# An audio tower on one core: every table of slots laid out anew

## The chip, the cores and the metric

The kernel runs on one core of one Trainium2 chip. The metric is the device time of a whole run in microseconds (us), the median of several runs. The engines are TensorE (PE in the profile, its weight loads PEld), VectorE (DVE), ScalarE (ACT), GpSimd (POOL) and SyncE (SP), which here issues every transfer (DMA).

## The reference

An input of 32 rows of 80,000 samples is cut into 626 overlapping frames of 256, each windowed and multiplied by a 256x128 cosine matrix. So each of 32 batches is h, 626 rows of 128. Then, per batch:

```
x1   = layernorm(h)
q,k,v = heads(x1)                    # 4 heads of 32
local = softmax(keep the 5 largest scores of each row) @ v @ Wo1 + bo1
q,k,v = heads(local)
glob  = softmax(all scores) @ v @ Wo2 + bo2
h2    = h + layernorm(x1 + glob) * gamma + beta
xa    = layernorm(layernorm(h2)) * g + b  -> @ attn_w + attn_b + residual
y     = gelu(xa @ fc1[e] + b1[e]) @ fc2[e] + b2[e]      # expert e fixed by position
out   = h2 + gelu(y @ next_w + next_b)
```

All is float32. The router's logits are computed in the reference and not used.

## The kernel before

The batches are taken through a software pipeline. Iteration j has two phases, X and Y, of 40 slots each (`SLOTS`), and works on up to seven batches at once: in the tables an entry `("up", -3, 0)` in slot 18 of X means part 0 of unit `up` of batch j-3. Nothing is scheduled at run time. The class `Plan` (lines 68 to 254) holds tables, and every engine walks the same slots and issues, in that order, what its own tables name. So the tables set the order of instructions on each engine's queue, and semaphores do the rest. A slot has no length of its own: it only orders.

The pieces of work:

- Scores (`score`, L579 to L591, table `S_AT`, one row per phase): for attention 1 in X and 2 in Y, 20 tiles (5 tiles of rows x 4 heads), each two matmuls into one of two banks. VectorE takes from each the 8 largest (attention 1, MAX8, L823) or the largest (attention 2, L826). Below, S1.k and S2.k are scores of the first and the second attention.
- Limits (`limits`, L828, in `JOBS`): per row a number to subtract before the exponential. `rows1` and `rows2` (L656) turn them into rows, ScalarE copies them to `limit_row`, and SP sends them into the stack (`send_limits`, L509), part 0 for 512 columns and part 1 for 114.
- Stacks: q and k are split into two float32r parts, `hi` by ScalarE (L754) and `lo` by VectorE (L913). When all four `lo` of an attention are there (`split`), SP sends them with 12 transfers (`send_stack`, L498) into one of two buffers of `stack1` or `stack2`. The first score waits for all 12.
- Transposed tiles (`turn`, L593, table `T_AT`): 25 per batch and attention, here T1.i for attention 1 and T2.i for attention 2, into a ring of three PSUM banks (`ring`) that they share with all units. ScalarE takes the exponential of each into `prob` (L735). T.0 waits for part 0 of the limits and T.20 for part 1.
- Masks (`mask`, L868, table `M_AT`, attention 1 only): VectorE drops what lies below the fifth.
- Product blocks (`values`, L610, table `V_AT`, here V1.b and V2.b): 15 per batch and attention, 8 or 16 matmuls for the values and as many for the sums. When the 5 blocks of a chunk are done, ScalarE copies the sums out (`copy_out`, L739, `O_AT`), VectorE takes reciprocals (`I_AT`) and multiplies (`D_AT`).
- Units (`UNITS`): all matmuls with weights. `mdct` makes h, `turn` transposes x1, `q1`, `k1`, `v1`, `q2`, `k2`, `v2`, `wo2`, `turn_n`, `mix`, `up`, `down`, `next` follow the reference.
- GpSimd does the layer norms and the sums around them (`front`, `residual`, `post`, `biased`, `final`), in a fixed order per iteration.
- SP's order per iteration is written out (L517 to L554) and isn't in the tables: limits 2 part 1, the spill read and written, stack 2 of batch j-1, limits 1 part 0, the output, stack 1 of batch j+1, limits 1 part 1, the expert's weights, limits 2 part 0, the next input.

In one slot PE does first its scores, then transposed tiles, then units, then product blocks. ScalarE does jobs, copies out, exponents, then units; VectorE maxima, jobs, masks and divisions, then `lo`. An instruction of a ring bank waits until the bank's user three places before is taken (L390 to L398), for q and k also until its `lo` is made:

```python
            if n >= BANKS:
                engine.wait_ge(ring_free, n - BANKS + 1)
                name, j, part = plan.order[n - BANKS]
                if name[0] in "qk":

                    a, w = int(name[-1]) - 1, int(name[0] == "k")
                    engine.wait_ge(split[a], 4 * j + qk_order(a, w, part))
```

## Time and profile before

| | |
|---|---|
| median of 3 runs | 2678.99 us (2678.97 to 2684.26) |
| profiled execution, its own time | 2688.49 us |
| its span, first to last instruction | 2686.7 us |
| PE busy | 2537.0 us, 94% of the span |
| DVE, ACT, POOL busy | 2087.9, 1633.6, 1229.8 us (78%, 61%, 46%) |
| weight loads (PEld) busy | 1914.0 us, 71% |
| mean granted clock of TensorE | 0.968 of full speed |
| transfers | 222.28 MB on SP's queue, 33.5% of 16 engines' time |

All times below are of the profiled execution, in us from the start of its span. A row of an engine in order of time gives start, duration, engine, line of the kernel, operation, output and inputs, shapes and count; in brackets the idle time of the engine before it and what ended it. Consecutive equal instructions are merged. Float32 matmuls appear as two instructions each, float32r ones as one. The chain of waits gives, followed back from the end of a stretch, what the last work waited for.

### The profile page before, as it was taken

What the parts mean: (1) busy time and instruction counts of PE and PEld (TensorE: products, weight loads), DVE (VectorE), ACT (ScalarE), POOL (GpSimd) and SP (SyncE); (2) the same over time, 40 slices, a digit from 0 to 9 for tenths busy, and PEclk for the clock granted to TensorE, in tenths of its full rate; (3) what the DMA queues carried; (4) which work ended last, traced back from release to release, by engine and by line L of the source; (5) the groups of instructions that cost most, each with busy time, mean ns of one, the idle gap of its engine ahead of it and who ended that gap; (6) DMA issues with size and microseconds to landing.
All of it is one profiled execution on the core that took longest, in us unless ns stands there. A gap on an engine that the chain in (4) does not pass through costs nothing.

```text
span 2686.7 us, 68481 instructions
## 1 busy us (share of the span) xinstructions
PE 2537.0 (94%) x26322; PEld 1914.0 (71%) x26322; DVE 2087.9 (78%) x3794; ACT 1633.6 (61%) x3134; POOL 1229.8 (46%) x2060
## 2 busy tenths in 40 slices
PE   5799999999999999999999999999999999999975
PEld 4466777777777777777777777777777777777653
DVE  3688888788878878888888888887888888888630
ACT  1355666666666666666666666666666666666643
POOL 3115444455544445545444554543555444454433
PEclk6799999999999999999999999999999999999987
DMA  3323332433343233234334423433332342333121
GB/s 85 76 73 66 92 99 69 103 94 84 84 97 89 77 99 100 75 85 105 82 84 101 97 75 85 105 87 79 95 97 75 91 103 71 96 90 83 44 51 33
DMA packets 111250, 226.66 MB, mean 84 GB/s; under 512 B 18832, under 2 KB 38864, under 8 KB 110928
## 3 DMA queue, kind: packets, MB, share of 16 engines
q1 hardware_dynamic: 110928, 222.28, 33.5%
q8 instruction: 212, 3.47, 0.6%
q14 instruction: 110, 0.90, 0.1%
HBM read 49.22 MB, written 31.23 MB: 30 GB/s over the span
## 4 chain that ended last, share of the span: by engine, by line
PE 58%; DVE 16%; SPq 9%; DMA 8%; POOL 4%; issue 3%; ACT 2%; POOLq 0%; ACTq 0%; DVEq 0%
PE ring L606 11%; PE product L626 10%; PE product L630 9%; SPq L504 8%; PE scores L590 7%; DVE most L826 6%; PE ring L693 5%; PE scores L591 5%; DVE prob L873 4%; PE ring L668 3%; DVE parts L913 2%; PE ring L646 2%; POOL hh L1010 2%; PE ring L676 2%; DMA stack1b<-limit_row 2%
## 5 line engine op out<-in xcount | busy, mean ns | idle before, releaser
L735 ACT ACTIVATE prob<-ring 128x512 f32<-128x512 f32 (+3 forms) x1600 | 872.1, 589 | 432.0 <-PE ring L606 271.9
L823 DVE MAX8 top<-scores 128x8 f32<-128x626 f32 (+1 forms) x640 | 503.2, 806 | 167.9 <-PE scores L591 166.5
L826 DVE TENSOR_REDUCE most<-scores 128x1 f32<-128x626 f32 (+1 forms) x640 | 493.8, 798 | 102.8 <-PE scores L591 102.2
L626 PE MATMUL product<-prob,val 128*32 128x256 f32 (+1 forms) x7680 | 532.8, 349 | 1.2 <-ACT stage L745 0.8
L630 PE MATMUL product<-prob,ones 128*32 128x256 f32 (+1 forms) x7680 | 521.2, 343 | 0.0
L873 DVE SCALAR_TENSOR_TENSOR prob<-prob 128x1024 f32<-128x1024 f32 (+3 forms) x480 | 485.5, 1023 | 39.0 <-ACT prob L735 38.4
L885 DVE RECIPROCAL stage<-stage 128x128 f32<-128x128 f32 (+1 forms) x320 | 284.3, 913 | 118.5 <-ACT stage L745 118.5
L1046 POOL TENSOR_TENSOR gz<-gz,h_old 128x640 f32<-128x640 f32 x32 | 53.0, 1655 | 666.7 <-ACT gz L766 666.7
L630 PEld LDWEIGHTS product<-prob,ones 128*32 128x32 f32 (+1 forms) x7680 | 241.3, 111 | 114.5 <-issue 6.8
L626 PEld LDWEIGHTS product<-prob,val 128*32 128x32 f32 (+1 forms) x7680 | 204.1, 110 | 135.7 <-issue 21.8
L745 ACT COPY stage<-product 128x512 f32<-128x512 f32 (+1 forms) x192 | 97.9, 510 | 228.9 <-PE product L630 228.9
L606 PE MATMUL ring<-stack1a 104*128 104x256 f32 (+3 forms) x960 | 168.3, 298 | 17.2 <-DVE parts L913 8.1
L606 PE MATMUL ring<-stack1b 104*128 104x256 f32 (+3 forms) x960 | 165.1, 294 | 14.5 <-DVE parts L913 6.8
L961 POOL TENSOR_TENSOR part<-stat 128x5 f32<-128x5 f32 x96 | 67.3, 701 | 230.6 <-DVE stat L902 230.6
L693 PE MATMUL ring<-xaT,expert 128*128 128x242 f32 (+1 forms) x512 | 168.5, 443 | 0.7 <-ACT xaT L757 0.7
L606 PEld LDWEIGHTS ring<-stack1a 104*128 104x128 f32 (+1 forms) x960 | 134.2, 193 | 49.1 <-DMA stack1a<-limit_row 10.9
L606 PEld LDWEIGHTS ring<-stack1b 104*128 104x128 f32 (+1 forms) x960 | 132.1, 190 | 44.7 <-DMA stack1b<-limit_row 10.1
L606 PE MATMUL ring<-stack2b 104*128 104x256 f32 (+3 forms) x960 | 154.9, 287 | 7.0 <-DMA stack2b<-limit_row 6.2
L606 PE MATMUL ring<-stack2a 104*128 104x256 f32 (+3 forms) x960 | 154.2, 286 | 4.2 <-DMA stack2a<-limit_row 3.4
L697 PE MATMUL ring<-gT,expert 128*128 128x242 f32 (+1 forms) x512 | 151.8, 441 | 3.0 <-ACT gT L763 3.0
L757 ACT ACTIVATE gT<-ring,expert 128x384 f32<-128x384 f32 (+1 forms) x256 | 132.7, 523 | 35.1 <-PE ring L693 30.8
L590 PE MATMUL scores<-stack1a 96*128 96x314 f32 (+1 forms) x320 | 133.8, 420 | 17.7 <-DMA stack1a<-parts 12.9
(141 smaller groups left out, 5024.7 us busy)
## 6 DMA issues: line engine op xcount, KB each, us to landing
stack1a<-parts SPq DMA_DIRECT2D x192, 160.0 KB, 3.8
stack1b<-parts SPq DMA_DIRECT2D x192, 160.0 KB, 3.8
stack2a<-parts SPq DMA_DIRECT2D x192, 160.0 KB, 3.8
stack2b<-parts SPq DMA_DIRECT2D x192, 160.0 KB, 3.8
spill<-hx SPq DMA_DIRECT2D x32, 640.0 KB, 2.9
hxp<-spill SPq DMA_DIRECT2D x32, 640.0 KB, 3.9
expert<-experts SPq DMA_DIRECT2D x32, 514.5 KB, 4.9
h_old<-h SPq DMA_DIRECT2D x32, 320.0 KB, 2.7
```

Source lines behind the costliest of these rows:

```text
L504: sp.dma_start(to[s * DK:(s + 1) * DK, :, h, :].bitcast(F32), parts[h * DK:(h + 1) * DK, pair, :].bitcast(F32),).then_inc(stacked[a], 16)
L590: pe.matmul(scores[0:m, k % 2, S0:S1], q, kk[:, 0:N0], start=True, stop=True)
L606: mm = pe.matmul(ring[0:m, at, x * n_c:(x + 1) * n_c], both[:, 1, h, j * P:j * P + m], both[:, 0, h, lo_c:lo_c + n_c], start=True, stop=True)
L626: pe.matmul(product[h * DK:(h + 1) * DK, 0, 0:n_c], val[a][0:m, j, h * DK:(h + 1) * DK], weights[:, h, :], start=(j == 0), stop=False)
L630: mm = pe.matmul(product[h * DK:(h + 1) * DK, 1, 0:n_c], ones[0:m, :], weights[:, h, :], start=False, stop=(j == NT - 1))
L693: mm = pe.matmul(o[:, 0:n_c], expert[:, k * P:(k + 1) * P], xaT[:, lo_c:lo_c + n_c], start=True, stop=True)
L697: mm = pe.matmul(o[:, 0:n_c], expert[:, HID + k * D:HID + (k + 1) * D], gT[:, k, lo_c:lo_c + n_c], start=(k == 0), stop=(k == KH - 1))
L735: act.activation(prob[0:m, plan.place_in(phase, b, BLOCKS, RING), heads[0]:heads[-1] + 1, 0:n_c], ring[0:m, n % BANKS, 0:len(heads) * n_c] ...
L823: dve.max(top[0:m, k, :], src).then_inc(scores_free, 1)
L826: dve.tensor_reduce(most[0:m, k:k + 1], src, AX.X, ALU.max, negate=True).then_inc(scores_free, 1)
L873: dve.scalar_tensor_tensor(here, here, KEPT, here, ALU.is_ge, ALU.mult).then_inc(masked, 1)
L885: dve.reciprocal(here[:, 1, at:at + size], here[:, 1, at:at + size]).then_inc(inverse_found, 1)
```

## The change

Only tables of `Plan` are replaced: `UNITS`, `S_AT`, `T_AT`, `M_AT`, `V_AT`, `O_AT`, `I_AT`, `D_AT` and `JOBS`. The batch offsets of all entries but one stay; the same instructions are issued, in another order on each engine. The exception is `limits2` part 1 (from X1 of the next iteration to Y39) and with it nothing in what it computes; `v1` part 1 and `turn` part 0 move from Y to the X before it in the same iteration, `gelus` from X38 to Y0. SP's order isn't touched. The title given to the change says that in laying the tables out the stacks' transfers were taken as served one behind the other; no code of the kernel carries that.

```diff
 
     UNITS = {
         X: {
-            4: [("v2", -2, 1)],
-            10: [("turn_n", -3, 0), ("v1", 0, 0)],
-            11: [("next", -4, 1), ("mix", -3, 0)],
-            15: [("rows2", -2, 1)],
-            18: [("turn_n", -3, 1), ("up", -3, 0)],
-            20: [("q2", -1, 0)],
-            22: [("k2", -1, 0), ("q2", -1, 1)],
-            26: [("k2", -1, 1)],
-            29: [("mix", -3, 1)],
-            30: [("up", -3, 1), ("up", -3, 2), ("up", -3, 3)],
-            32: [("up", -3, 4), ("up", -3, 5)],
-            34: [("up", -3, 6)],
-            36: [("up", -3, 7)],
-            37: [("rows1", 0, 0)],
+            3: [("rows2", -2, 1)],
+            8: [("next", -4, 1)],
+            9: [("turn_n", -3, 0)],
+            11: [("v1", 0, 0)],
+            12: [("mix", -3, 0)],
+            13: [("v2", -2, 1)],
+            14: [("turn_n", -3, 1)],
+            17: [("up", -3, 0)],
+            20: [("up", -3, 1), ("up", -3, 2), ("q2", -1, 0)],
+            21: [("k2", -1, 0)],
+            24: [("mix", -3, 1)],
+            26: [("up", -3, 3)],
+            27: [("q2", -1, 1), ("k2", -1, 1)],
+            30: [("v1", 0, 1), ("up", -3, 4)],
+            33: [("turn", 1, 0), ("up", -3, 5)],
+            37: [("up", -3, 6)],
+            38: [("up", -3, 7)],
+            39: [("rows1", 0, 0)],
         },
         Y: {
             0: [("mdct", 2, 0)],
-            1: [("v1", 0, 1)],
-            7: [("turn", 1, 0)],
-            9: [("wo2", -2, 0)],
-            14: [("wo2", -2, 1), ("turn", 1, 1)],
-            15: [("down", -3, 0)],
-            19: [("q1", 1, 0)],
-            20: [("q1", 1, 1), ("k1", 1, 0)],
-            22: [("down", -3, 1), ("rows1", 0, 1)],
-            23: [("k1", 1, 1)],
-            25: [("mdct", 2, 1)],
-            32: [("next", -3, 0)],
-            36: [("v2", -1, 0)],
-            39: [("rows2", -1, 0)],
+            6: [("wo2", -2, 0)],
+            7: [("rows1", 0, 1)],
+            10: [("wo2", -2, 1)],
+            12: [("v2", -1, 0)],
+            14: [("turn", 1, 1)],
+            17: [("down", -3, 0)],
+            19: [("q1", 1, 0), ("q1", 1, 1)],
+            21: [("k1", 1, 0), ("k1", 1, 1)],
+            22: [("down", -3, 1)],
+            26: [("next", -3, 0)],
+            33: [("mdct", 2, 1)],
+            37: [("rows2", -1, 0)],
         },
     }
 
 
     S_AT = (
-        (0, 4, 5, 6, 7, 10, 12, 13, 14, 18, 20, 23, 25, 28, 29, 30, 31, 32, 34, 34),
-        (0, 0, 1, 1, 2, 4, 8, 9, 10, 11, 14, 18, 18, 20, 21, 23, 26, 33, 36, 39),
+        (0, 4, 5, 7, 8, 9, 12, 13, 14, 19, 19, 22, 24, 25, 26, 29, 29, 32, 32, 35),
+        (0, 0, 1, 2, 3, 4, 4, 6, 11, 15, 16, 18, 19, 20, 20, 23, 25, 35, 35, 39),
     )
 
     T_AT = (
-        (2, 2, 3, 5, 5, 6, 6, 7, 8, 13, 13, 14, 15, 18, 20, 25, 26, 29, 31, 32, 32, 37, 37, 37, 37),
-        (2, 5, 9, 10, 12, 13, 15, 16, 17, 23, 23, 25, 28, 28, 28, 31, 33, 34, 37, 37, 39, 41, 41, 41, 41),
+        (1, 1, 4, 5, 5, 7, 7, 7, 8, 11, 12, 14, 14, 17, 18, 22, 24, 25, 31, 31, 32, 37, 38, 38, 38),
+        (2, 2, 6, 6, 7, 11, 12, 17, 18, 18, 24, 26, 29, 29, 33, 33, 35, 35, 35, 38, 38, 38, 39, 39, 41),
     )
 
-    M_AT = (10, 17, 20, 23, 25, 27, 32, 34, 37, 38, 38, 39, 42, 42, 43)
+    M_AT = (10, 15, 19, 23, 28, 29, 30, 30, 34, 35, 37, 39, 39, 41, 46)
 
     V_AT = (
-        (13, 17, 24, 24, 24, 28, 28, 35, 35, 35, 41, 42, 42, 42, 42),
-        (28, 28, 30, 30, 30, 37, 37, 37, 41, 41, 43, 45, 47, 47, 47),
+        (16, 16, 16, 23, 23, 29, 29, 36, 36, 36, 43, 43, 43, 44, 44),
+        (29, 29, 30, 30, 31, 36, 36, 36, 39, 39, 41, 41, 41, 46, 47),
     )
 
     O_AT = (
-        (25, 35, 47),
-        (31, 42, 51),
+        (24, 35, 44),
+        (35, 41, 54),
     )
 
     I_AT = (
-        (23, 24, 38, 39, 49),
-        (34, 42, 49, 49, 50),
+        (29, 29, 36, 39, 49),
+        (31, 41, 57, 57, 60),
     )
 
     D_AT = (
-        (28, 43, 50),
-        (50, 53, 57),
+        (35, 41, 49),
+        (56, 57, 62),
     )
 
     JOBS = {
         X: {
-            1: [("limits2", -2, 1)],
-            9: [("stats_h", 1, 0)],
-            32: [("limits1", 0, 0)],
-            34: [("limits1", 0, 1)],
-            38: [("gelus", -3, 0)],
+            8: [("stats_h", 1, 0)],
+            34: [("limits1", 0, 0)],
+            35: [("limits1", 0, 1)],
         },
         Y: {
-            14: [("stats_hh", -2, 0)],
-            26: [("limits2", -1, 0)],
+            0: [("gelus", -3, 0)],
+            13: [("stats_hh", -2, 0)],
             29: [("stats_h2", -2, 0)],
+            30: [("limits2", -1, 0)],
+            39: [("limits2", -1, 1)],
         },
     }
 
```

## Rows read from the trace of the kernel before

**Rows 1.** The page: TensorE's granted clock in 40 slices, in tenths.
```profile
PEclk6799999999999999999999999999999999999987
```

**Rows 2.** The chain of waits of the whole run: start us, us, what.
```profile
445.39 1.79 PE ring L646 x16
...
1110.27 2.40 DMA stack1b<-limit_row
...
2334.61 1.79 PE ring L646 x16
```

**Rows 3.** PE waits, 300 to 2470 us: line, releaser, us total, times, longest.
```profile
PE ring L606 <- DVE parts L913: 10.3, 28, 0.8
PE ring L606 <- DMA stack1a<-limit_row: 5.8, 7, 1.8
PE ring L606 <- DMA stack1b<-limit_row: 5.6, 7, 1.3
PE ring L606 <- DMA stack2a<-limit_row: 3.1, 9, 0.5
```

**Rows 4.** SP in order of time: start us, us, line, tiles, count.
```profile
1221.11 8.99 SPq L504 DMA_DIRECT2D stack2a<-parts  x12
1234.47 0.72 SPq L512 DMA_DIRECT2D stack1b<-limit_row  x1
```

**Rows 5.** VectorE in order of time, the last part of stack2's split.
```profile
1220.57 0.45 DVE L913 SCALAR_TENSOR_TENSOR parts<-ring,fcol,parts 128x242 fp32r<-128x242 f32 x1
```

**Rows 6.** The chain of waits from 900 us: start us, us, what.
```profile
907.01 0.65 SPq L504
...
914.15 5.44 DMA stack2a<-parts
```

**Rows 7.** PE in order of time, 1216 to 1241 us.
```profile
1218.33 0.57 PE L668 MATMUL ring<-attnT,wf 128*128 128x242 f32 x2
...
1233.14 0.41 PE L660 MATMUL ring<-ident_r,limit 128*8 128x128 f32 x4
1233.38 0.37 PE L590 MATMUL scores<-stack2a 96*128 96x314 f32 x1
...
1236.39 0.38 PE L676 MATMUL ring<-mat,x1T 128*114 128x128 f32 x2
...
1237.63 0.47 PE L606 MATMUL ring<-stack1b 104*128 104x256 f32 x2
```

**Rows 8.** The chain of waits from 1151 us, PE behind `k2`.
```profile
1221.55 0.24 PE ring L606 x2
1221.78 0.41 PE ring L683 x2
1222.19 0.43 PE ring L686 x4
1222.63 0.15 PE scores L590
...
1222.93 1.94 PE ring L693 x6
```

**Rows 9.** PE in order of time, two waits for stack1's limits.
```profile
795.16 0.66 PE L606 MATMUL ring<-stack1b 104*128 104x114 f32 x4 [1.27 <-DMA stack1b<-limit_row]
...
1191.46 0.66 PE L606 MATMUL ring<-stack1a 104*128 104x114 f32 x4 [0.88 <-DMA stack1a<-limit_row]
```

**Rows 10.** VectorE in order of time, the 114-column reciprocal.
```profile
1163.82 0.86 DVE L885 RECIPROCAL stage<-stage 128x114 f32<-128x114 f32 x1
```

**Rows 11.** The chain of waits from 1151 us, one lone block.
```profile
1207.78 0.57 PE product L626 x8
...
1208.78 0.34 PE scores L590
```

**Rows 12.** Stretches: busy us of PE to POOL, granted clock, DMA, GB/s.
```profile
798.00:802.00 4.00, 4.00 (x37) 2.13 (x36) 3.97 (x8) 1.11 (x2) 3.79 (x7) 0.50 0.40 97
...
1188.00:1192.00 4.00, 3.12 (x47) 1.84 (x40) 3.28 (x4) 0.52 (x2) 3.05 (x6) 1.00 0.91 213
```

## The prediction, on record before the changed kernel ran

> **What bounds the kernel now.** The page comes first: TensorE (PE) is busy 2537.0 of 2686.7 us, its clock full in nearly every slice between the first and the last few [rows 1]. Then the chain of waits over the whole run, read only for its regular mark: the 16 matmuls of `mdct` part 0 stand at 445.39 and, 24 iterations later, at 2334.61 [rows 2], so one iteration takes 78.72 us. Then PE's own waits between 300 and 2470 us, 27.6 iterations [rows 3]: 10.3 us for `lo` of the first attention's keys (28 times, once per iteration), 11.4 us for the second limits transfer of stack1, 5.5 us for the first of stack2 (3.1 for one of its two buffers, shown, and 2.4 for the other). With the smaller rows that is about 1.1 us per iteration. All else that PE does is work which the tables only permute, so a layout can hardly win more than this, plus what switching between kinds of matmuls costs and what the clock loses after the longest waits.
>
> The margins matter more than the waits. A stack is sent by 12 transfers that SP issues one by one, 9.0 us for the twelve in the iteration at 1221 [rows 4], 7.1 from the first issue to the last in that at 907 [rows 6]. In the iteration at 1220 us `lo` of `k2` part 1 ends at 1221.02, SP starts at 1221.11 [rows 4, 5], and the first scores of that stack start right behind `rows1` part 0 (1233.14) at 1233.38 without a wait [rows 7]: 12.4 us. At 907 us the same chain takes 907.01 + 7.10 + 5.44 = 919.59 for its last landing, 12.6 us, and there the chain that ended last runs through it [rows 6]. The typical need is thus 12.1 to 12.6 us, and the present tables leave 12.4. The first limits of stack1 are as tight: `rows1` starts at 1233.14, SP issues its transfer at 1234.47 [rows 4], the first transposed tile of the first attention (T1.0) starts at 1237.63 [rows 7], so that transfer lands in at most 3.1 us. The shortest landing of limits in the chain of the whole run is 2.40, a smaller transfer [rows 2]. So the need between `rows1` and T1.0 is 1.33 plus 2.4 to 3.1; I take 4.4, bounds 3.75 and 4.49, since the wait of T2.0 for a transfer of the same size [rows 3] shows such landings over 3 us.
>
> **The change part by part, per iteration.**
>
> *Sending stack2 and the limits of stack1 (X27 to Y2).* `k2` part 1 goes from X26 to X27. What matters is the PE work between it and the scores at Y0. Before, from its start at 1218.33 to 1233.38, 15.05 us [rows 7]. Out of this stretch go two scores (0.15 + 0.15 each), one tile T2.17 (0.24), `mix` part 1 (0.41 + 0.43) and `up` parts 1 to 3 (1.94) [rows 8]: 3.6 us. Into it come `v1` part 1 and `turn` part 0, five pieces of 128 columns, which I put at 0.22 and 0.44 by the 0.43 of four such matmuls: 0.66 us. So 12.1 us are left. From the start of `k2` part 1 to the end of its `lo` it took 2.7 us before, because VectorE had reciprocals and a MAX8 in front; in the new order only `up` part 3 and `q2` part 1 are ahead, so the least is its matmuls 0.4, ScalarE's `hi` 0.47, VectorE's `lo` 0.45 [rows 5] and handovers, 1.4 us. That leaves 12.1 - 1.4 = 10.7 us against a need of 12.1: PE waits 1.4 us at the first score. The bounds: 0.9 (PE stalls inside the stretch for the ring's three banks and fills part of it, at the same cost) to 1.9 (the 12.6 us case).
>
> The same stretch is short from a second side. `rows1` part 0 moves from X37 to X39, still the last unit before Y0, but `v1` part 1, product block V2.10 and one score, which stood between it and T1.0, are gone from there: 1236.39 to 1237.63, 1.24 us [rows 7]. 4.49 - 1.24 = 3.25 us against 4.4: 1.15 us late (bounds 0.5 and 1.25), if the scores weren't late already. The two waits lie one behind the other on PE, and the first counts toward the second, so the stretch costs the larger, 1.4 us, not the sum. This is the main term, and that two independent chains give it is why I trust it.
>
> *`q1`/`k1` and stack1 (Y19 to Y38).* All four units are done by Y21 instead of Y23. VectorE has to take 3 maxima (0.76), a mask (1.13), 2 more maxima and four `lo` between S2.12 and T1.11, and is as late as before: the 0.37 us that PE waits for `lo` [rows 3] stays, moved (bounds 0 and 0.8). Behind the last `lo` PE now has T1.11, `next` 0 (0.81), T1.12 and 13, V1.0 to 4 (4.5), T1.14 and 15, `mdct` 1 (0.45), two scores, three tiles, V1.5 to 7 (2.8), `rows2` 0 and T1.19, 12.1 us in all; before it was 12.35. The limits transfer is behind the twelve on SP: about 9 us to issue [rows 4] and some 4 to land, so up to a microsecond over the cover now (PE idle 0.88 at 1191 and 1.27 at 795) [rows 9]. 0.25 us less cover means 0.25 us more wait. Bounds 0 to 0.6.
>
> *`rows2` part 0* goes ahead of T1.19 (Y39 to Y37), and five tiles, a score and two product blocks now stand between it and T2.0: over 5 us for a need of 4.7. The wait of 5.5 us over 27.6 iterations goes: -0.20.
>
> *`wo2` part 1* comes at Y10, its reciprocal and product in slot 9 on VectorE behind the maxima of slots 0 to 6. Between block V2.14 and it PE has one score, three tiles, `wo2` part 0 and `rows1` part 1, 2.3 us; the chain between them (ScalarE's copy, a maximum, the reciprocal of 0.86 [rows 10], the product, handovers) takes 2.4 to 2.7: +0.25, bounds 0 to 0.6. SP's transfers and POOL behind it start earlier and wait for nothing new: `rows2` part 1, `next` part 1 and the spill behind them come earlier in X on SP and POOL, `xt` and `expert` are issued behind waits that are over by then.
>
> *Runs of product blocks.* Each run costs PE more than its blocks: 0.57 for the first eight matmuls, where eight inside a run take 0.43, and 0.34 for the score behind, where others take 0.15 [rows 8, 11]. There are 13 runs now and 12 after: -0.2 (bounds -0.35 to 0). The gelus, now at Y0, keep their place behind `rows1` in ScalarE's order: 0. Masks and reciprocals of VectorE that wait in line for exponents from Y30 on end before the blocks that need them: 0, up to 0.3 if one is late.
>
> Sum: 1.4 + 0.25 - 0.20 + 0.25 - 0.2 = +1.5 us per iteration, over 30 iterations that have both stacks +45 us. Fill and drain: PE waits there for chains the tables don't shorten; I take 0, bounds -8 to +8.
>
> **The clock.** The wait of 1.27 us at 794 us was followed by a granted clock of 0.50 from 798 (1.2 instead of 2.4 GHz), full again only after 802; the one of 0.88 us at 1190 was followed by none [rows 9, 12]. Half of some 6 us is lost so, 3 us. Waits over 1.1 us are rare in the steady part [rows 3], where the longest are 1.8 and 1.3. With 1.4 us once per iteration such a low can come each time or never: 0 to +3 us per iteration. No row shows a wait at this place, so I take less than the middle, 0.85 us, +25 us.
>
> Profiled execution: 2688.49 with a span of 2686.7, 9.5 us above the median 2678.99 of the timed runs. 2688.5 + 70 = 2758.5; as a median 2679 + 70 = 2749, said as 2750.
>
> The Trainium skill ("TensorE: Matmul & The Clock Gate", section on HAM oscillation in real kernels) tells of a kernel in which a DMA wait repeated in each tile throttled the engine in each tile. By that rule the clock would fall in every iteration here, which is the third case below; the row at 1190 us speaks against every wait doing it, that at 798 us for it [rows 12].
>
> **The rivals.**
> (A) The waits come and the clock holds: 2679 + 45 = 2724. For it: the 0.88 us at 1190 that left the clock alone [rows 9, 12]. Against: 1.4 us is longer than the 1.27 us after which it fell.
> (B) The clock falls nearly every time: 45 + 30 x 2.7 = 126, 2805.
> (C) Faster. It needs the stack2 chain to take no more than 10.7 us from the last `lo` to the last landing, and the first limits 3.25 us from `rows1`. If the last of the twelve landed in under 4 instead of 5.44 us the first would hold; with 2.4 us to land, the second costs only 0.5. Then the gains can outweigh: 0.20 + 0.2, up to 0.7 of waits for `lo` and for stack1's limits, and 0.4 of lows of the clock that go with them, 1.5 - 0.5 = 1.0 us x 30 = 30 at most, less part of it for `wo2`: about 2655. It decides where the slack of the first score crosses zero.
> (D) Gains and losses cancel, that is the stretch costs under 0.4 us: 2679.
>
> **Chances.** Forecast (waits, and some lows of the clock) 0.38, own range 2733 to 2780; A 0.28; B 0.14; C 0.14; D 0.06. No change means within 0.2% (2673.6 to 2684.3), about what a measurement of this kernel can tell. Slower 0.80, same 0.06, faster 0.14. The range, with some 0.1 left out at either side: 2664 to 2805.
>
> **What would show it.** In the changed kernel's PE waits a row of scores for stack2's transfers, some 30 times and 1 us or more, or one of T1.0 for the limits of stack1 (sum near 1.4 us per iteration); the row for stack2's limits gone; the one for stack1's limits somewhat larger; `mdct` marks some 80 to 81 us apart; more slices with a granted clock under 1. If those scores start without a wait, the step that counts PE work between `k2` part 1 and Y0 is wrong, and the forecast with it.

## The result, and the profile after

The changed kernel takes 2702.2 us (median of 9 runs, 2691.4 to 2712.6) beside 2681.3 for the kernel before on the same chip (9 runs, 2675.0 to 2686.8): ratio 1.0079, 95% interval 1.0061 to 1.0096. It is slower, by 21 us. Forecast were 70, so the direction was right and the size was not. The profiled execution took 2712.6 us, the longest of the nine.

The page of the kernel after: its span, the busy time of each engine, TensorE's granted clock in 40 slices, and the shares of the chain that ended last by engine.

```profile
span 2710.8 us, 68484 instructions
PE 2508.1 (93%) x26322; PEld 1948.0 (72%) x26322; DVE 2113.1 (78%) x3794; ACT 1636.6 (60%) x3134; POOL 1213.7 (45%) x2060
...
PEclk6799998999999999999999999999999999999987
...
PE 61%; SPq 13%; DVE 9%; DMA 8%; issue 3%; POOL 3%; ACT 2%; POOLq 0%; DVEq 0%; ACTq 0%
```

The same last line in the page of the kernel before, which I had not used:

```profile
PE 58%; DVE 16%; SPq 9%; DMA 8%; POOL 4%; issue 3%; ACT 2%; POOLq 0%; ACTq 0%; DVEq 0%
```

Three things don't fit "the same work with more waits". PE is busy 28.9 us less than before (2537.0), though it does the same 26322 instructions. The slices of the clock [rows 1] differ in one digit (the means over the whole run in more: 0.957 of full speed, and 0.968 before). And the chain that ended last goes through SP's queue for 13% instead of 9%, but through VectorE for only 9% instead of 16%: something was lost at the transfers, and something was gained at VectorE.

PE's waits between 300 and 2470 us (line, releaser, us in total, times, longest), which answer to [rows 3]:

```profile
PE scores L593 <- DMA stack2b<-parts: 21.6, 14, 2.0
PE scores L593 <- DMA stack2a<-parts: 20.9, 13, 1.8
PE ring L683 <- ACT xf L453: 11.7, 28, 0.4
PE ring L671 <- issue: 9.1, 28, 0.3
PE ring L609 <- DMA stack1b<-limit_row: 5.9, 7, 1.3
PE scores L593 <- DVE most L829: 5.2, 22, 0.6
PE ring L609 <- DMA stack1a<-limit_row: 4.6, 5, 1.1
```

The first two rows are the wait that the main term of the prediction is about: 42.5 us in 27 iterations, 1.57 each, in every one. The third is `wo2` part 1 (0.42 per iteration), the fourth `k1` part 1, the sixth the scores behind V2.12 and around it. The row of T2.0 for stack2's limits [rows 3] is gone, and stack1's limits are late by about as much as before (10.5 us instead of 11.4).

The chain of waits of the kernel after, one such place (start us, us, what):

```profile
917.66 0.45 DVE parts L916
918.19 0.65 SPq L507
...
925.03 1.63 SPq L507
926.71 3.65 DMA stack2a<-parts
930.40 0.41 PE scores L593
...
931.25 3.24 PE ring L649 x16
```

Before, PE ran past this point without a wait [rows 7]. Now the chain from the last `lo` (ends 918.11) through the twelve transfers (last landing 930.36) is what ends last: 12.25 us, where I had put 12.1. The last row is the mark, `mdct` part 0, and it shows the clock too: these 16 matmuls take 1.79 us at full clock [rows 2], and 3.24 here.

Marks of the kernel after from the chain of the whole run:

```profile
373.16 1.78 PE ring L649 x16
456.72 3.17 PE ring L649 x16
...
2352.80 2.73 PE ring L649 x16
```

and the mark of the kernel before that answers to the first:

```profile
366.76 1.79 PE ring L646 x16
```

From 366.76 to 2334.61 [rows 2] are 25 iterations of 78.71 us; after, from 373.16 to 2352.80, 25 of 79.19. So the profiled pair, 24.1 us apart, splits into 6.4 us up to the first of these marks, 11.8 in the steady part (0.47 per iteration, not the 2.35 of the prediction) and 5.9 behind it. Before, all 25 marks from 445 on take under 1.8 us; after, 10 of the 25 from 456 on take 2.6 to 3.5, so the clock was low right after the wait in four iterations of ten.

### The profile page after: what moved, and what is told of

Its sections match the earlier page's. It is cut to its first block, busy times and chain, and to the rows that moved or that the text cites. A ratio compares the mean times of both kernels' runs of the same rounds, so it can differ in the third digit from the quotient of the medians.

```text
span 2710.8 us, 68484 instructions
## 1 busy us (share of the span) xinstructions
PE 2508.1 (93%) x26322; PEld 1948.0 (72%) x26322; DVE 2113.1 (78%) x3794; ACT 1636.6 (60%) x3134; POOL 1213.7 (45%) x2060
## 4 chain that ended last, share of the span: by engine, by line
PE 61%; SPq 13%; DVE 9%; DMA 8%; issue 3%; POOL 3%; ACT 2%; POOLq 0%; DVEq 0%; ACTq 0%
SPq L507 13%; PE ring L609 11%; PE product L629 9%; PE product L633 8%; PE scores L593 7%; PE scores L594 5%; PE ring L671 4%; DVE most L829 3%; PE ring L696 3%; PE ring L649 3%; DMA stack2b<-parts 3%; DMA stack2a<-parts 3%; PE ring L700 2%; PE ring L679 2%; DVE parts L916 2%
## 5 line engine op out<-in xcount | busy, mean ns | idle before, releaser
L876 DVE SCALAR_TENSOR_TENSOR prob<-prob 128x1024 f32<-128x1024 f32 (+3 forms) x480 | 512.9, 1084 | 20.8 <-ACT prob L738 20.3
L629 PEld LDWEIGHTS product<-prob,val 128*32 128x32 f32 (+1 forms) x7680 | 210.2, 110 | 133.3 <-issue 18.7
L696 PE MATMUL ring<-xaT,expert 128*128 128x242 f32 (+1 forms) x512 | 177.4, 440 | 0.6 <-ACT nrmT L434 0.6
L609 PE MATMUL ring<-stack2b 104*128 104x256 f32 (+3 forms) x960 | 172.0, 297 | 3.6 <-DMA stack2b<-limit_row 3.1
L609 PE MATMUL ring<-stack2a 104*128 104x256 f32 (+3 forms) x960 | 168.4, 292 | 0.4 <-ACT xaT L760 0.2
L609 PE MATMUL ring<-stack1a 104*128 104x256 f32 (+3 forms) x960 | 158.0, 288 | 10.2 <-DMA stack1a<-limit_row 7.7
L1013 POOL TENSOR_TENSOR hh<-xf,hxp 128x640 f32<-128x640 f32 x32 | 50.3, 1572 | 261.1 <-ACT xf L453 261.1
L593 PE MATMUL scores<-stack2a 96*128 96x314 f32 (+1 forms) x320 | 126.0, 398 | 38.5 <-DMA stack2a<-parts 32.2
L964 POOL TENSOR_TENSOR part<-stat 128x5 f32<-128x5 f32 x96 | 44.5, 464 | 258.5 <-DVE stat L905 258.5
L593 PE MATMUL scores<-stack2b 96*128 96x314 f32 (+1 forms) x320 | 123.8, 391 | 37.5 <-DMA stack2b<-parts 28.9
L609 PEld LDWEIGHTS ring<-stack2b 104*128 104x128 f32 (+1 forms) x960 | 139.9, 191 | 24.0 <-issue 13.9
```

The lines of the kernel that those rows point to most:

```text
L593: pe.matmul(scores[0:m, k % 2, S0:S1], q, kk[:, 0:N0], start=True, stop=True)
L609: mm = pe.matmul(ring[0:m, at, x * n_c:(x + 1) * n_c], both[:, 1, h, j * P:j * P + m], both[:, 0, h, lo_c:lo_c + n_c], start=True, stop=True)
L629: pe.matmul(product[h * DK:(h + 1) * DK, 0, 0:n_c], val[a][0:m, j, h * DK:(h + 1) * DK], weights[:, h, :], start=(j == 0), stop=False)
L696: mm = pe.matmul(o[:, 0:n_c], expert[:, k * P:(k + 1) * P], xaT[:, lo_c:lo_c + n_c], start=True, stop=True)
L876: dve.scalar_tensor_tensor(here, here, KEPT, here, ALU.is_ge, ALU.mult).then_inc(masked, 1)
```

## The experiments

Each run is told by its median and its ratio to the kernel before on the same chip. "Excess" below is the time from start to start of PE's groups beyond what the same groups take where nothing holds them; it comes from the traces' start times and is not a row of the profile.

### The stretch that was forecast: one unit alone, and undone

b_k2late, the kernel before with one unit moved:

```diff
-            26: [("k2", -1, 1)],
-            29: [("mix", -3, 1)],
+            29: [("k2", -1, 1), ("mix", -3, 1)],
```

> The kernel before with one unit moved: part 1 of k2 from slot X26 to X29, ahead of part 1 of mix. As in the changed kernel, two scores, two product blocks and a tile now lie ahead of it and not behind it, so stack2 is sent some 1.5 us later against the first score of Y. If the wait of the changed kernel there (1.63 us idle) is a loss of its own, this edit alone costs 1.5 to 1.9 us per iteration and some lows of the clock on top: 2681 + 30 x 1.7 + 10 to 25 = 2740 to 2760, well above the changed kernel itself, which must then win about 50 us elsewhere. The rival says that the rest of the change is worth little and the wait is partly hidden: 2700, like the changed kernel.

Measured: 2757.6 us, ratio 1.0287 (1.0253 to 1.0321). Its waits (300 to 2400 us):

```profile
PE scores L589 <- DMA stack2a<-parts: 18.8, 13, 1.7
PE scores L589 <- DMA stack2b<-parts: 18.7, 13, 1.7
```

One unit moved costs 73 us, as the first of the two forecasts had it: 1.44 us of idle in each iteration, and 13 of 25 marks at a low clock. The changed kernel has this wait too, slightly longer, and is 55 us faster than this one. So the rest of the new tables must earn about 55 us. In my sum everything but this wait and the clock came to +0.1 us per iteration, 3 us.

a_k2early undoes the late splits in the changed kernel; a_both also sends the limits of attention 1 earlier:

```diff
-            24: [("mix", -3, 1)],
+            24: [("q2", -1, 1), ("k2", -1, 1), ("mix", -3, 1)],
-            27: [("q2", -1, 1), ("k2", -1, 1)],
...
-            37: [("up", -3, 6)],
-            39: [("rows1", 0, 0)],
+            37: [("up", -3, 6), ("rows1", 0, 0)],     # a_both only
```

> The changed kernel with part 1 of q2 and k2 moved from X27 to X24, ahead of part 1 of mix. Stack2 is then sent about 2.3 us earlier against the first score of Y, whose wait (1.63 us idle) should be gone. My prediction said that a second chain, from rows1 to the first tile of attention 1 (T1.0), is short of 1.15 us by itself; if so, T1.0 now waits 1.0 to 1.2 us and only 0.6 to 0.8 us per iteration are won: 2702 - 20 = 2680, less some lows. The rival, that this second chain has slack, gives 2702 - 30 x 1.86 - 10 = 2636.

> As the one before, and rows1 part 0 moved from X39 to X37, ahead of three tiles and a part of up (1.7 us of PE work). Both chains into Y are then covered: no wait at the first score of Y nor at T1.0. Expected 2702 - 30 x 1.86 - 15 (lows of the clock) = 2631, range 2620 to 2650. If the new waits weren't what holds the changed kernel back, it stays at 2690 to 2700.

Measured: a_k2early 2665.3 us, 0.9928 (0.9909 to 0.9947); a_both 2640.7 us, 0.9859 (0.9818 to 0.9899), the fastest whole kernel of the study. PE's waits of a_k2early, 300 to 2400 us:

```profile
PE ring L608 <- DMA stack1a<-limit_row: 18.4, 19, 1.4
PE ring L608 <- DMA stack1b<-limit_row: 16.4, 17, 1.9
```

The two rows hold the waits of T1.20 as well as those of T1.0. T1.0's alone are 0.93 us of idle per iteration. So with the scores' wait gone, the second chain of the prediction comes out from under it: the first tile T1.0 waits for stack1's limits. With `rows1` earlier as well both are gone, and the marks are 76.80 us apart. (a_k2early came out 15 us below the 2680 that were expected, a_both inside its range.) The two edits together give back some 60 us (ratios 1.0079 and 0.9859), where the forecast had 42 + 25 = 67 for this stretch with its clock. That part of the prediction was right in place and about right in size; all else, put at +3, was worth about 21 - 60, some -40.

a_rows moves `rows1` alone, to see that the second chain is really hidden behind the first:

> The kernel after with rows1 part 0 alone moved from X39 to X37, so the limits of attention 1 are on their way some 1.5 us earlier, and q2, k2 part 1 stay at X27. Theory: the first turned tile of Y had been late by 0.9 to 1.2 us only where the wait of the first score of Y was gone; with that wait in place it is hidden, and the time is unchanged: 2702 (2695 to 2709). Rival: the limits' transfers lie ahead of stack 2's in the queue and letting them out earlier helps the score too: 2675 to 2692.

Measured: 2708.6 us, 1.0086 (1.0056 to 1.0116), beside 1.0079 for the kernel after. The first score still waits 1.52 us, and 15 of 25 marks are at a low clock. Nothing gained, as expected: of two waits on one path only the longer counts.

### Where 40 us came from: who holds TensorE in Y10 to Y28

My first reading was that VectorE holds PE there by waits that no idle row shows. Here is why they can hide. PE in order of time, the kernel before (start us, us, line, tile, shape, count, idle before): the ninth score of Y, `down` part 1, `rows1` part 1, T1.12 and the first product block.

```profile
1242.62 0.39 PE L590 MATMUL scores<-stack2a 96*128 96x314 f32 x1
...
1251.75 1.80 PE L697 MATMUL ring<-gT,expert 128*128 128x242 f32 x8
1253.59 0.21 PE L660 MATMUL ring<-ident_r,limit 114*8 114x114 f32 x1
...
1257.13 0.94 PE L606 MATMUL ring<-stack1b 104*128 104x256 f32 x6 [0.36 <-DVE parts L913]
1258.00 0.64 PE L626 MATMUL product<-prob,val 128*32 128x256 f32 x8
```

From the ninth score to the first block it takes 15.38 us, with 0.36 of idle ahead of T1.12. The same places in b_all (below), where neither VectorE nor ScalarE has much to do:

```profile
1197.29 0.39 PE L590 MATMUL scores<-stack2a 96*128 96x314 f32 x1
...
1205.74 1.80 PE L697 MATMUL ring<-gT,expert 128*128 128x242 f32 x8
1207.19 0.39 PE L660 MATMUL ring<-ident_r,limit 114*8 114x114 f32 x1
...
1210.15 0.95 PE L606 MATMUL ring<-stack1b 104*128 104x256 f32 x6 [0.17 <-DVE parts L913]
1211.03 0.64 PE L626 MATMUL product<-prob,val 128*32 128x256 f32 x8
```

13.74 us for the same matmuls. `down` part 1 shows how: both rows say 1.80 us of work and no idle, but what follows starts 1.84 us after it in the one and 1.45 in the other. Records of matmuls can overlap, as the profile models their ends: in b_all the 1.80 us from 1205.74 reach beyond the next group's start at 1207.19. A wait shorter than the overlap shows no idle, only a later start. In [rows 7], too, the group of 0.41 us at 1233.14 is followed by one that starts 0.24 later.

Eight kernels leave out work of VectorE or ScalarE, so that their waits for TensorE shrink; what they compute is no longer the result, and only their times are used. Each cut was made in the order before (b_) and in a newer one: a_nomask has the order of the kernel after, the c_ kernels that of a_both. Cut to the lines that matter:

```diff
 # all eight but b_act and c_act: masks on one column of each head
-                here = prob[0:rows(j), plan.place_in(1, b, BLOCKS, RING), :, 0:CHUNK[chunk][1]]
+                here = prob[0:rows(j), plan.place_in(1, b, BLOCKS, RING), :, 0:1]
 # b_lean, c_lean: and the maxima of attention 2 over half the columns (b_all, c_all: over 64)
-                src = scores[0:m, k % 2, S0:S0 + C]
+                src = scores[0:m, k % 2, S0:S0 + (C if phase == 0 else 313)]
 # the same four: a scale in the exponential, so that it stays finite
-                               ACT.Exp).then_inc(ring_free, 1)
+                               ACT.Exp, scale=1.0 / 4096 if phase == 0 else 1.0).then_inc(ring_free, 1)
 # b_act, c_act, b_all, c_all: exponentials of 32 columns of each head, in and out;
 # GpSimd fills prob once at the start
-                act.activation(prob[0:m, plan.place_in(phase, b, BLOCKS, RING), heads[0]:heads[-1] + 1, 0:n_c],
-                               ring[0:m, n % BANKS, 0:len(heads) * n_c].rearrange("p (h c) -> p h c", c=n_c),
+                act.activation(prob[0:m, plan.place_in(phase, b, BLOCKS, RING), heads[0]:heads[-1] + 1, 0:32],
+                               ring[0:m, n % BANKS, 0:len(heads) * n_c].rearrange("p (h c) -> p h c", c=n_c)[:, :, 0:32],
```

> Left out: of each of the 15 masking operations of Y (L874) only the first column of each head is computed, so VectorE loses nearly all of that work and every wait stays in its place. Theory (before the change, VectorE's masks and maxima hold TensorE between Y10 and Y28 by waits too short to show as idle; that stretch is 2.6 us longer per iteration than the work in it, with 0.49 us of visible idle): the excess goes with the masks, the iteration falls by 1.8 us or more and the time to 2630 (2610 to 2645). Rival (the excess is the cost of switching between kinds of matmuls and has nothing to do with VectorE): only the visible 0.5 us goes, and the time is 2665 to 2675.

> The same cut in the kernel after the change (first column of each head alone in L877). Theory: here VectorE held TensorE less (the excess of Y10 to Y28 is 1.4 us, 0.75 of it visible), so the cut gives about 0.9 us per iteration and the time is 2675 (2660 to 2685), and the change's price, 21 us with whole masks, rises to 45 us without them (30 to 65). Rival: both kernels lose the same and the price stays at 15 to 25 us.

Measured: b_nomask 2656.2 us, 0.9905 (0.9877 to 0.9934), a gain of 28, not 54. a_nomask 2698.1, 1.0055 (1.0028 to 1.0082), a gain of 4, not 27; the change's price is 42 us without masks, as the theory said, but not for its reason. From the ninth score to the first block b_nomask needs 14.52 instead of 15.38: masks hold 0.86 us, of which 0.45 had shown as idle. In a_nomask the wait of `k1` part 1 goes (0.49 from start to start), and the clock takes it back: its marks are low in 18 of 25 iterations instead of 10, though the wait ahead of them is no longer than it was (1.55 of idle, and 1.57 in the kernel after).

> The kernel before with little of VectorE's work of Y left: the masks as in b_nomask (first column of each head) and the 20 row maxima of attention 2 (L826) over 64 of 626 columns; the exponentials of attention 2 take their argument times 1/4096 so that they stay finite. Every wait stays in its place. b_nomask lost 0.86 of the 2.07 us per iteration by which starts between Y10 and Y30 come late. Theory (the other 1.2 us are waits on maxima, unseen in the idle rows as well): the excess of that stretch goes to under 0.3 us and the time to 2620 (2605 to 2635). Rival (they are the price of changing between kinds of matmuls, which the tables before pay more often): 2645 to 2660.

> The same cuts in a_both (the kernel after with q2 and k2 part 1 at X24 and rows1 part 0 at X37). Its stretch Y10 to Y30 has 0.7 us of excess. Theory: it loses about 0.7 us per iteration and is at 2615 (2600 to 2630), and the 43 us that lie between a_both and the kernel before shrink to 5 (-10 to 15). Rival (kinds of matmuls): both lose the same and 25 us or more stay between them.

(The text on record says 64 columns; the two kernels took the maxima over 313 of 626, 0.48 us each instead of 0.80.) Measured: b_lean 2635.8 us, 0.9819 (0.9794 to 0.9843), c_lean 2592.3, 0.9659 (0.9635 to 0.9683). Both lose about the same, and the distance between the orders, 43 us with whole work, is still 43. So VectorE alone is not the reason of that distance, which my first theory had expected to shrink to 5.

> The kernel before with most of ScalarE's exponentials left out: each (L736) computes the first 32 columns of each head instead of 256 or 114, and the tile of the weights is filled once at the start so that the rest holds numbers. VectorE's work is whole, every wait is in its place. Theory A (b_lean and c_lean took half or more of VectorE's work of Y away and the 43 us between the two orders stayed, so what the order before pays in Y14 to Y28 is waits for a place in the ring, three banks that ScalarE empties in 0.6 us each): the excess of Y10 to Y28 falls by 1 us per iteration or more, 2640 to 2655. Rival B (price of the order of matmuls itself, no engine holds it): within 15 us of the kernel before, 2670 to 2690.

> The same cut in a_both. Theory A: its ring users stand further apart, so it loses less than b_act: 2625 (2615 to 2635), and the 43 us between the two orders go down to 25 or less. Rival B: 43 us stay (38 to 48).

> The kernel before with the cuts of b_lean and b_act together (masks on one column of each head, the maxima of attention 2 over 64 of 626 columns, exponentials on 32 columns of each head, those of attention 2 of an argument times 1/4096): neither VectorE nor ScalarE can hold TensorE between Y10 and Y28, so what is left there is the order of the matmuls. b_lean took 2636. Theory A: 2595 (2585 to 2610). Rival B: 2625 to 2640.

> The same in a_both; c_lean took 2592. Theory A: 2580 (2570 to 2590), 25 us or less from b_all. Rival B: 2585 to 2595, 38 us or more from b_all.

Measured: b_act 2672.7 us, 0.9965 (0.9945 to 0.9985); c_act 2639.3, 0.9833 (0.9806 to 0.9860); b_all 2597.8, 0.9685 (0.9656 to 0.9714); c_all 2574.6, 0.9588 (0.9556 to 0.9620). Mean time from the ninth score of Y to the first block of attention 1, 25 iterations each (the two orders have different work in it, so compare down a column):

| | order before | order of a_both | whole kernels apart |
|---|---|---|---|
| all work | 15.38 | 13.78 | 43 us |
| VectorE relieved (lean) | 14.21 | 13.17 | 43 us |
| ScalarE relieved (act) | 15.37 | 13.77 | 33 us |
| both (all) | 13.74 | 13.17 | 23 us |

ScalarE alone relieved changes nothing in this stretch, VectorE alone 1.2 us, both 1.64. In b_act PE's wait for VectorE's `lo` grew instead (300 to 2400 us; [rows 3] has 10.3 for it before):

```profile
PE ring L606 <- DVE parts L913: 23.6, 27, 0.9
```

What ScalarE had held unseen, VectorE then held in view. So in this stretch the ring's places are held by whichever of the two comes later. In the new order the two hold PE 0.6 us there (all of it VectorE). That is 1.0 us per iteration of the gain, and the 43 us between the orders shrink to 23 when both engines are relieved, by 20 (12 by the ratios) and not to 0. b_act came out where rival B had it, c_act between the two, b_all and c_all where theory A had them: theory A (ScalarE's hold of the ring) and the one before it (VectorE's) are each true for a part. The last column can't be read off the stretch alone. It is of medians with 5 to 22 us between the runs of one kernel (by the ratios the four distances are 38, 43, 35 and 26 us; from mark to mark the profiled pairs are 1.91, 1.39, 0.91 and 0.42 us apart, low clocks included), and the cuts change the rest of the iteration too: with VectorE relieved the orders come 0.56 us closer in the stretch and no closer in time, with ScalarE relieved 10 us closer in time and no closer in the stretch. The other half of the stretch's gain stays when the engines have little to do: its excess is then 1.2 us in the order before and 0.3 in the new one. Whether this is the price of the matmuls' own order or of holds that the cuts left in place (ScalarE's copies of units, VectorE's `lo`: b_all still has 0.17 us of idle ahead of T1.12) is not settled by these runs.

b_mask and b_vrun were to find single terms:

```diff
-    M_AT = (10, 17, 20, 23, 25, ...      # b_mask
+    M_AT = (10, 17, 24, 24, 25, ...
-        (13, 17, 24, 24, 24, ...         # b_vrun, V_AT
+        (17, 17, 24, 24, 24, ...
```

> The kernel before with two masks of VectorE moved: blocks 2 and 3 of attention 1 from slots Y20 and Y23 to Y24, behind the last lo of k1. The work is the same. The theory: in the kernel before VectorE holds PE back between Y18 and Y28 by about 1.2 us per iteration, of which the idle rows show 0.35 only, since waits shorter than the overlap of matmuls show no idle time. Then 0.8 to 1.2 us per iteration go, 24 to 36 us, and stack1 is sent a microsecond or two earlier, which takes the 0.36 us wait of T1.20 too: 2681 - 35 to 2681 - 50. The rival, that the idle rows are the whole wait: -0.35 and -0.36, and 2660 or above.

> The kernel before with the first product block of Y moved from slot X13 to X17, where the second already stands: one run of product blocks fewer, nothing else changed. If a run costs the 0.33 us per iteration by which start-to-start times came out here (predicted: 0.2), the time is 9 us lower: 2672 (2665 to 2678). Rival: the block was hidden by its neighbours or the later place makes a new wait, and the time stays at 2678 to 2688.

Measured: b_mask 2673.0 us, 0.9963 (0.9946 to 0.9979); b_vrun 2688.7, 1.0018 (1.0000 to 1.0036). Where the waits went, in b_mask and in b_vrun:

```profile
PE product L626 <- DVE prob L873: 22.3, 27, 1.1
```

```profile
PE scores L590 <- DVE top L823: 6.9, 27, 0.3
```

Two masks later free `k1`'s `lo`, and the product blocks then wait 0.8 us for these masks. b_mask came out where its rival had it, b_vrun just above the range of its rival. One run of blocks fewer saves 0.2 us per iteration from start to start (the two blocks take 1.87 instead of 2.00, the tile ahead 0.08 less), and a score that the run had covered now comes 0.42 late, 0.26 of it as idle; from S1.6 to S1.12 it takes 0.20 us longer than before. A price of 0.2 for a run is borne out by this, not one of 0.33, and taking the run away gained nothing.

### Can the new order be bettered

```diff
 # a_best: a_both and
-    M_AT = (10, 15, 19, 23, ...
+    M_AT = (10, 15, 22, 23, ...
-        (29, 29, 36, 39, 49),            # I_AT, X; D_AT, X alike: 49 to 45
+        (29, 29, 36, 39, 45),
 # a_best2: a_both and
-            10: [("wo2", -2, 1)],
+            11: [("wo2", -2, 1)],
 # a_m20: a_both and
-    M_AT = (10, 15, 19, 23, ...
+    M_AT = (10, 15, 20, 23, ...
 # a_m20s: a_m20 and
-        (..., 24, 25, 26, 29, 29, 32, 32, 35),   # S_AT, X
+        (..., 24, 25, 26, 29, 30, 32, 32, 35),
```

> After with q2 part 1 and k2 part 1 from X27 to X24, rows1 part 0 from X39 to X37 (these two gave 2641), the last reciprocal and the product of X from slots 49 to 45 (it feeds wo2 part 1, which waits 0.42 us in each iteration) and the third mask from Y19 to Y22. Theory: the wo2 wait goes (0.4 us), VectorE's early hold of the scores at Y18 to Y20 a little (0.2 us): 0.6 x 30 = 18 us, 2623 (2610 to 2635). Rival: VectorE is full there, what is moved only meets another of its waits, and the time stays at 2635 to 2650.

> a_both with wo2 part 1 moved from Y10 to Y11, behind the ninth score and a turned tile. It waits 0.42 us for its place in the ring (ScalarE's copy of xf). Theory: the place goes to the turned tile instead, with one score of 0.29 us as new cover: 0.25 us per iteration, 2633 (2626 to 2640). Rival: what is behind it now waits as long and nothing is gained: 2638 to 2648.

> a_both with one mask moved by one slot (Y19 to Y20), behind the lo parts of q1 and two maxima instead of ahead of them. k1 part 1 is 0.49 us late per iteration because its place in the ring waits for q1's lo part, which stands behind that mask of 1.1 us. Theory: that wait goes and nothing later is late, as VectorE's total up to Y22 is the same: 0.45 us per iteration, 2628 (2620 to 2635). Rival: VectorE is full between Y10 and Y30, the wait turns up again at a score or at the product blocks of Y30, 2638 to 2650.

> a_m20 and the 17th score of X from X29 to X30, behind the two product blocks, where it waited 0.19 us for VectorE's top-8 of the 15th. Theory: the blocks cover that wait, another 0.15 us per iteration, 2623 (2614 to 2631). Rival: a switch more between blocks and scores eats it: the same as a_m20 or 5 us above it.

Measured: a_best 2645.6 us, 0.9866 (0.9842 to 0.9891); a_best2 2659.8, 0.9913 (0.9886 to 0.9940); a_m20 2658.0, 0.9908 (0.9884 to 0.9933); a_m20s 2661.7, 0.9919 (0.9891 to 0.9948). a_best and a_m20s came out where their rivals had them, a_best2 and a_m20 some 10 us above theirs. None beats a_both's 2640.7 (0.9859); the four were measured on other chips, so the ratios compare better than the times, and the intervals of the last three still overlap that of a_both. The marks of the profiled executions point the same way: 77.45, 77.54, 77.84 and 77.51 us apart, and 76.80 in a_both. PE's waits in a_best, then in a_m20:

```profile
PE product L627 <- DVE prob L874: 25.8, 53, 0.8
PE ring L681 <- ACT xf L451: 10.3, 27, 0.4
```

```profile
PE ring L607 <- DVE parts L914: 29.1, 27, 1.1
```

A mask one slot later takes away `k1`'s wait of 0.49 us and makes T1.10 wait 1.08 for the next `lo`. Nor did the earlier product help `wo2` part 1, which waits for its bank, not for its input. a_best2 is the plainest lesson: its list of waits no longer has the row of `wo2` (11.3 us in a_both), and its visible idle fell from 1.35 to 0.98 us per iteration. Yet it is 19 us slower by the medians, 14 by the ratios, and the start-to-start times show where: T1.5, `wo2` part 1 itself, `v2`, `turn` part 1, S2.12 and `q1` each start 0.1 to 0.3 us later behind what precedes them than in a_both, and none of them has an idle row worth naming.

## Why the prediction was wrong in size

Per iteration, in us; "measured" is from start to start in the profiled executions, which is 0.1 to 0.2 more than the idle of the rows. Such a split is good to 0.1 or 0.2 us: it depends on what is taken as a group's least time.

| step | predicted | measured |
|---|---|---|
| first score of Y waits for stack2 | +1.4 | +1.74 (idle 1.57) |
| T1.0 hidden behind it | 0 | 0 (shown by a_k2early and a_rows) |
| T1.20, stack1's limits | +0.25 | -0.06 |
| T2.0, stack2's limits | -0.20 | -0.40 |
| `wo2` part 1 | +0.25 | +0.5 (idle 0.42) |
| scores S2.4 to S2.6 | not in the sum | +0.4 |
| one run of product blocks | -0.2 | -0.33 (b_vrun shows -0.2) |
| the ninth score of Y to the first block of attention 1 | 0 | -1.9 |
| clock | +0.85 | +0.5 |
| sum | +2.35 | +0.45 |

- **The step that failed** is the sentence in the first part: "All else that PE does is work which the tables only permute, so a layout can hardly win more than this". It took the idle rows, about 1.1 us per iteration, for the whole of PE's waiting, and left only switching and the clock beside it. The kernel before was held 1.64 us between the ninth score and the first block by VectorE and ScalarE. Only 0.59 us of that stretch is idle, and 0.35 of it stands in a row of waits. The forecast for `q1`/`k1` names the very queue on VectorE (3 maxima, a mask, 2 maxima, four `lo`) and says "is as late as before", price 0: it compared one wait, the 0.37 us of [rows 3], where it had to compare the stretch. The new order of that stretch was the largest single effect of the change, -1.9 where the sum had 0, larger than the main term. About half of it (1.0) is shown to be the two engines' hold; the other half is measured, and its cause open.
- **The main term was right**: the place, a wait in every iteration, the cover (12.1 - 1.4 = 10.7 forecast; 10.6 measured from the end of the last `lo`, mean) and the need. Its size was 0.3 too low, inside its bounds of 0.9 to 1.9. The second chain of 1.15 us appeared, with 0.93 us of idle, once the first was gone. (One sum of the prediction is off by a hundredth or so: 907.01 + 7.10 + 5.44 is 919.55, and [rows 6] gives 914.15 + 5.44 = 919.59. Nothing hangs on it.)
- **T1.20** was forecast to be later because its cover fell from 12.35 to 12.1. The cover measured 12.36, about as before (12.5). The sum of the groups behind the last `lo` was thus 0.26 too low, more than the whole term; in which group is not shown.
- **T2.0 and `wo2`** had the right sign and half the measured size. `wo2` waits for its bank (ScalarE's copy of `xf`), not for the division that I followed.
- **Fill and drain** were put at 0, with bounds of 8 us together on either side; they took 6.4 and 5.9 us more than before, together outside these bounds. The wait of the first score stands in those iterations too, and the granted clock is lower: 0.86 up to the first mark and 0.90 behind the last, where it was 0.88 and 0.92.
- **The clock**: the forecast let it fall after part of the waits, and it did, in 10 of 25 iterations. What it took in the steady part was 0.5 instead of 0.85. Over the whole run it may have been more. An estimate from the lower clock in the fill and the drain, 0.02 of some 370 and of some 355 us, is up to 15 us more beside the 0.5 x 25 = 13 of the steady part, which together would be about the 25 of the forecast. How much of the 15 TensorE would have used is not shown; fill and drain are 12.3 us longer in all. Three windows of the kernel after, one wait with a low behind it (us, busy of PE to POOL, granted clock, DMA, GB/s):

```profile
925.00:929.00 4.00, 3.67 (x39) 2.83 (x28) 3.25 (x13) 3.27 (x8) 0.00 (x0) 1.00 0.90 186
929.00:933.00 4.00, 2.60 (x14) 2.60 (x15) 1.53 (x2) 3.97 (x4) 0.00 (x0) 0.79 0.16 23
933.00:937.00 4.00, 3.86 (x45) 3.47 (x48) 2.02 (x4) 3.06 (x5) 1.55 (x1) 0.78 0.17 51
```

and, from the chain of the kernel after, the iteration ahead of it, with the same wait for the same transfers and a mark at full clock:

```profile
847.22 3.71 DMA stack2b<-parts
850.93 0.04 issue
850.97 0.41 PE scores L593
...
851.82 1.79 PE ring L649 x16
```

Across the last two windows the clock is at 1.2 instead of 2.4 GHz for some 3.4 us (a mean of 0.79 and 0.78 over 4 us each, where the low level counts 0.5). The Trainium skill ("TensorE: Matmul & The Clock Gate", section on HAM oscillation in real kernels) tells of a kernel in which a wait for a transfer in each tile throttled the engine in each tile, and puts that wait at about 3 to 5 us. The waits here are about half as long or less, so the prediction took that case further than it reaches when it read from it a fall in every iteration, which would have been the 2805 of rival B. What the runs show is between never and always. Without such waits (a_both) all 25 marks are at full clock; with waits of 1.4 to 1.6 us they are low in 10 of 25 here, 13 in b_k2late, 15 in a_rows and 18 in a_nomask. The wait of T1.0 of 0.93 us in a_k2early left the granted clock at 1.00 over its 25 iterations.

Of the rivals, A (the clock holds) with 2724 and D (gains and losses cancel) with 2679 lie equally near to 2702. A had the wait and not the clock; D's condition, a stretch that costs under 0.4 us, did not hold. C asked for a shorter chain of transfers and did not come true; what came true is that a gain elsewhere, which neither forecast nor C had beyond 1.0 us, nearly paid for the wait. That the kernel came out slower at all, as forecast, was in part luck: the main term and a gain that the forecast did not have are of about the same size.

## What to carry to other kernels

When a layout is judged by a profile, compare start-to-start times of a whole stretch with what its pieces take where nothing holds them, and look at which engines the chain that ended last runs through; a list of idle rows is a lower bound of the waiting, and here it showed about a third of it in the stretch that decided (0.59 of 1.64 us). The wait of a chain that crosses engines (last `lo`, twelve issues, landing, first score) was forecast here to 0.3 us from its rows and its cover, so it is the first thing to mend: three units moved back made this kernel 1.4% faster than the one before, instead of 0.8% slower. Where engines are nearly full, moving one instruction moves the wait and seldom removes it: of four kernels built on a_both, by moving masks, a reciprocal, a unit or a score, none gained, one was 5 us slower by its median and three 17 to 21 (13 to 16 by the ratios).

## What the runs showed of the hardware that was not expected

- After waits of 1.4 to 1.6 us, once per 79 to 81 us at the same place, TensorE's clock fell in 10, 13, 15 or 18 of 25 iterations, each counted in one execution of a kernel. Less work on VectorE with the same wait (a_nomask) made lows more frequent, not rarer, and not in one execution alone: the mean granted clock is 0.949 to 0.954 in its five runs and 0.957 to 0.962 in the nine of the kernel after.
- The same eight matmuls carry a duration of 1.80 us in the profile whether the next group starts 1.45 or 1.84 us after their first. So the duration of such a group did not tell here how long PE was kept by it.
- One unit three slots later (b_k2late) cost 73 us, of which the visible idle of the steady part is 37.5 (18.8 + 18.7). In the profiled pair 50 us stand in 25 steady iterations (80.71 from mark to mark, 13 of 25 marks with a low clock) and 19 in the fill and the drain.
